# First attention of a two-layer language model: the steps at which the routing work runs, a third score bank, and one bank instead of two for chunks, products and keys

## The chip, the cores and the metric

One core of one Trainium2 chip runs the whole kernel. Its engines run on their own and meet at semaphores: TensorE (PE in the profile, its weight loads PEld), VectorE (DVE), ScalarE (ACT), GpSimd (POOL) and SyncE (SP, which issues DMAs). The metric is the device time of one execution in microseconds (us), lower is better. Every kernel computes in fp32 unless a name says otherwise.

## The reference, cut to what matters

The model embeds 8 sequences of 512 tokens, and then runs two layers of attention and feed-forward. The change lies in the phase that computes the first attention and the routing of the first feed-forward:

```python
# attention, 32 heads of 16, every 4 heads share keys and values
probs = softmax(where(causal, q @ k.T / 4, -inf));  out = probs @ v
h = h + (out.reshape(B, S, 512) @ weight_quant(wo).T)
...
# h = h + ffn(layernorm(h)), and the ffn normalises once more
xf = layernorm(layernorm(h)) * gamma + beta
best_cluster = argmax(sign(xf) @ cluster_sigs.T)
tile_idx = argmax(where(in_cluster, sign(xf) @ tile_sigs.T, -inf))   # one of 64 tiles of 8 features
x_slice = take_along_axis(xf, DIMS[tile_idx])                       # 8 numbers of each token
tile_min, tile_max = the least and greatest x_slice number of all tokens of each tile
```

The later phases look these up, run the second attention, and the mixture of 8 experts.

## The kernel before, in words

The kernel is a chain of phases: `phase_project` (a_), `phase_attend` (c_), `phase_lookup` (l_), `phase_mix` (b_), `phase_three` (m_). Each has its own tiles. The change touches `phase_attend` alone, which runs from 383 to 1439 us of the span.

**Steps.** Each engine runs one unrolled program over steps s. A group is 4 heads of one sequence, and its 4 x 512 x 512 lower triangle of scores is cut into 11 units (`PER`), one a step: four of 512 columns, four of 384, two of 2 x 256 and one of 4 x 128. So a sequence has 8 groups or 88 steps, and the phase 704. At step s PE makes the transposed scores of the unit of step s - 20 (`transposed`, L250, for the exponentials of ACT), and then the scores of its own unit (`scores`, L228 and L231), of which DVE takes the row maxima (`row_max`, L307). The scores of unit x lie in bank `at.s_banks[x % len(at.s_banks)]`, and they wait for the row maxima of unit `x - len(at.s_banks)`:

```python
after(pe, at.max, seq, at.units, x - len(at.s_banks) + 1, set_count(at))
```

The transposed scores use banks 2 and 3, the row maxima's transpose bank 4, the attention output 5. Banks 6 (`CHUNK_BANK`) and 7 (`PRODUCT_BANK`) hold the routing work.

**Events.** All other work hangs on steps. An event with number n that belongs to group g runs at step 11 g + 10 + n, behind that step's units in program order (`group_done`). Its place in a group of steps is therefore p = (10 + n) mod 11. PE's own lumps are `products` at p0 (the probabilities times the values, L268), the transpose of the maxima at p1 (L239) and of the output at p3 (L276). DVE's own are `max_low` at p3 (L311) and `norm` at p4 (L317, L324). No engine passes an instruction that waits, so the numbers are the schedule.

**Routing events.** Every second group a chunk of 128 features of the attention output is transposed (L1191, p6), rounded by ACT and its remainder taken by DVE (`lower`, L1063, p8). The others hang on the last group of a sequence q (`at_last`, `at_tile`), and run while PE is already on sequence q + 1: four `product`s (L1204) with `take_product` (L1069), the statistics (L1081), `centre` (L1104) with POOL's add (L988), statistics again (L1085), `scale` (L1111) with POOL's two operations (L992, L994), ACT's sign (L1036), four `turn_sign` (L1216) with ACT's copy (L1042), `keys` (L1223), `take_key`, `greatest`, `choose`, then four `pick` (L1130) and four `gather` (L1135), and the extremes of the tiles (`find_ends` to `best`, L1139 to L1161). In what follows **round k** (0 to 7) is the stretch of steps from one p0 to the next, counted so that the products of a sequence begin at p9 of round 2, and an event with number n lies in round (7 + (10 + n) div 11) mod 8.

Of the kernel before, what the change touches and what calls it, by code (L numbers as in the profile page):

```python
# [852 lines left out]
def phase_attend(nc, carried, keep, a, scratch):  # L853

    with ExitStack() as ctx:
        signals = []
        CHUNK, CHUNK_HI, CHUNK_LO = (LAG + n for n in (9, 10, 11))
        PRODUCT, PRODUCT_TAKEN = [LAG + 12 + 4 * t for t in range(NT)], [LAG + 15 + 4 * t for t in range(NT)]
        STATS, AGGR = [n + 2 for n in PRODUCT_TAKEN], PRODUCT_TAKEN[-1] + 4
        CENTRE = AGGR + 4  # L860
        AGAIN, AGAIN_AGGR = [CENTRE + 4 + 2 * t for t in range(NT)], CENTRE + 13
        SCALED = [AGAIN_AGGR + 4 + t for t in range(NT)]
        AFFINE = [n + 2 for n in SCALED]
        SIGN = [AFFINE[0] + 4 + 2 * t for t in range(NT)]
        H_STORE, H_LOAD = AGAIN_AGGR, SCALED[-1] + 6
        SIGN_TURN, SIGN_TAKEN = [SIGN[-1] + 4 + 3 * t for t in range(NT)], [SIGN[-1] + 6 + 3 * t for t in range(NT)]
        KEY = SIGN_TAKEN[-1] + 2
        KEYED, KEY_MAX, CHOSEN = KEY + 2, KEY + 4, KEY + 6
        PICK, PICKED = [KEY + 8 + t for t in range(NT)], [KEY + 13 + t for t in range(NT)]
        ENDS, SPREAD_ENDS, FOLD, BEST = KEY + 18, KEY + 20, KEY + 23, KEY + 25  # L870
        assert KEYED < PRODUCT[0] + H0 // 4 * PER
# [4 lines left out]
        def sem(name):  # L876
# [4 lines left out]
        at = Attention(nc, ctx, sem, "at", H0, DH0, True, scratch["q0"], scratch["k0"], carried["sp"], carried["pool"],  # L881
                       ((0, 1), (2, 3), 4, 5, None), BEST + 1, B)
        at.buffers(sb, "at")
        CHUNK_BANK, PRODUCT_BANK = 6, 7
        square, wo, wscale, ssign = (keep[n] for n in ("square", "wo", "wscale", "ssign"))
# [73 lines left out]
        with nc.Block() as block:  # L959
# [15 lines left out]
            def _(pool):  # L975
# [14 lines left out]
                def affine(q, t):  # L990
# [5 lines left out]
                attend_pool(pool, at, whole,  # L996
                            [(AGGR + 1, at_last(inverse(0)))] + [(CENTRE + 1 + 2 * t, at_tile(add_centred, t)) for t in range(NT)]
                            + [(AGAIN_AGGR + 1, at_last(inverse(1)))] + [(AFFINE[t], at_tile(affine, t)) for t in range(NT)])

# [50 lines left out]
            def _(dve):  # L1050
# [71 lines left out]
                def choose(q):  # L1122
                    dve.wait_ge(kmax_ready, q + 1)
                    dve.tensor_tensor(keep["onehot"][:, tiles(q)], key[:], kmax[:].unsqueeze(2).to_broadcast([P, NT, NTILE]),
                                      ALU.is_equal).then_inc(chosen, 1)

                def pick(q, t):
                    dve.wait_ge(chosen, q + 1)
                    dve.wait_ge(affine_done, q * NT + t + 1)
                    dve.tensor_tensor(picked[:, t].rearrange("p (n s) -> p n s", s=SLICE), xf[:, t].rearrange("p (n s) -> p n s", s=SLICE),  # L1130
                                      keep["onehot"][:, q * NT + t].unsqueeze(2).to_broadcast([P, NTILE, SLICE]), ALU.mult).then_inc(pick_ready, 1)
# [6 lines left out]
                def find_ends(q):  # L1138
                    dve.tensor_scalar(pen[:], keep["onehot"][:, tiles(q)], 1.0, BIG, ALU.subtract, ALU.mult)  # L1139
                    dve.wait_ge(picked_ready, q * NT + NT)  # L1140
                    dve.tensor_reduce(ends[:, 0], keep["slice"][:, tiles(q)], AX.X, ALU.max)
                    dve.tensor_reduce(ends[:, 1], keep["slice"][:, tiles(q)], AX.X, ALU.min, negate=True).then_inc(ends_ready, 1)

                def spread_ends(q):
                    dve.wait_ge(ends_ready, q + 1)
                    for e in range(2):
                        dve.tensor_tensor(cand[:, e], keep["onehot"][:, tiles(q)], ends[:, e].unsqueeze(2).to_broadcast([P, NT, NTILE]),
                                          ALU.mult).then_inc(cand_ready, 1)
                    for e in range(2):
                        dve.wait_ge(cand_ready, q * 4 + e + 1)  # L1150
                        dve.tensor_tensor(cand[:, e], cand[:, e], pen[:], ALU.add).then_inc(cand_ready, 1)

                def fold(q):
                    dve.wait_ge(cand_ready, q * 4 + 4)
                    for e in range(2):
                        last = dve.tensor_reduce(cmax[:, e], cand[:, e].rearrange("p t n -> p n t"), AX.X, ALU.max)
                    last.then_inc(fold_ready, 1)

                def best(q):
                    dve.wait_ge(fold_ready, q * 2 + 2)  # L1160
                    dve.tensor_tensor(keep["best"][:], keep["best"][:], cmax[:], ALU.max).then_inc(fold_ready, 1)  # L1161
# [3 lines left out]
                           + [(STATS[t], at_tile(first_stats, t)) for t in range(NT)]  # L1165
                           + [(AGGR, at_last(aggregate(0))), (AGGR + 1, at_last(variance(0)))]
                           + [(CENTRE + t, at_tile(centre, t)) for t in range(NT)]
                           + [(AGAIN[t], at_tile(second_stats, t)) for t in range(NT)]
                           + [(AGAIN_AGGR, at_last(aggregate(1))), (AGAIN_AGGR + 1, at_last(variance(1)))]
                           + [(SCALED[t], at_tile(scale, t)) for t in range(NT)]  # L1170
                           + [(KEYED, at_last(take_key)), (KEY_MAX, at_last(greatest)), (CHOSEN, at_last(choose))]
                           + [(PICK[t], at_tile(pick, t)) for t in range(NT)]
                           + [(PICKED[t], at_tile(gather, t)) for t in range(NT)]
                           + [(ENDS, at_last(find_ends)), (SPREAD_ENDS, at_last(spread_ends)), (FOLD, at_last(fold)), (BEST, at_last(best))])

            @block.tensor
            def _(pe):
# [6 lines left out]
                def turn_chunk(g):  # L1184
                    if g % 2:
                        c = g // 2
                        pe.wait_ge(at.normed, g + 1)
                        if c > 0:
                            pe.wait_ge(olo_ready, c)
                        for t in range(NT):  # L1190
                            last = pe.transpose(ps[CHUNK_BANK][:, t * P:(t + 1) * P], x[:, t, c % NT * P:(c % NT + 1) * P], ident)  # L1191
                        last.then_inc(o_t, 1)

                def product(q, t):
                    n = q * NT + t
                    if t == 0:
                        pe.wait_ge(olo_ready, n + NT)
                        if q > 0:
                            pe.wait_ge(key_ready, q)
                    else:  # L1200
                        pe.wait_ge(h_done, n)
# [6 lines left out]
                def turn_sign(q, c):  # L1208
                    n = q * NT + c
                    if c == 0:  # L1210
                        pe.wait_ge(h_done, n + NT)
                        pe.wait_ge(sign_ready, n + NT)
                    else:
                        pe.wait_ge(sign_taken, n)
# [1217 lines left out]
```

## Time and profile before

| | us |
|---|---|
| median of 3 runs (lowest, highest) | 3363.05 (3358.96, 3365.48) |
| the profiled execution | 3362.48, of which its span 3360.7 |
| attention of one sequence with routing, 631.6 to 757.9 us | 126.3 |
| a group of heads without routing, 480.6 to 490.9 us | 10.3 |

The profiled execution is 0.6 us under the median, so its rows can be read as those of a usual run. The granted clock (PEclk) is a share of TensorE's full speed: 1.00 is 2.4 GHz, 0.50 is 1.2 GHz, the only two levels it has, and a number between them is their mix over the stretch.

### The profile page before, as it was taken

The numbers are of one execution on the slowest core, as the hardware profiler recorded it, in microseconds if no ns is written. First come the engines' busy times: TensorE is split into PE (matmuls) and PEld (weight loads), VectorE is DVE, ScalarE is ACT, GpSimd is POOL, SyncE is SP. The second block draws the span as 40 slices with busy tenths as digits, with TensorE's granted clock in tenths as the row PEclk, the third lists the DMA queues.
The fourth block names the chain that finished last, engine by engine and source line by source line (L and its number), as shares of the span: only waits on it lengthen the run. The fifth ranks groups of instructions, "written<-read, shape, count | busy, mean of one in ns | idle before, by whom it ended". The sixth has DMA issues, their size and how long they took to land. (4 is left out here: it accounts for less than half of the span.)

```text
span 3360.7 us, 43893 instructions
## 1 busy us (share of the span) xinstructions
PE 2797.7 (83%) x14520; PEld 1695.6 (50%) x14520; DVE 1790.1 (53%) x3340; ACT 963.9 (29%) x1971; POOL 928.4 (28%) x1480
## 2 busy tenths in 40 slices
PE   4667498888888888539898959999998698999998
PEld 3555255555555555314444435555554686665443
DVE  4444576766666666338787744444442584332223
ACT  2322164444444444201111113333432102222000
POOL 1110034244244244325454402222221002221222
PEclk8788598988988988769899959999998679999998
DMA  3223322122122121022343364455450624433343
GB/s 114 109 110 125 67 56 59 35 69 59 34 69 59 34 69 44 13 103 88 113 150 113 125 173 111 125 150 133 114 138 26 257 76 151 131 127 107 109 141 113
DMA packets 145672, 336.13 MB, mean 100 GB/s; under 512 B 22409, under 2 KB 34889, under 8 KB 135122
## 3 DMA queue, kind: packets, MB, share of 16 engines
q1 hardware_dynamic: 124370, 249.92, 25.3%
q0 software_dynamic: 11904, 37.76, 3.9%
q10 hardware_dynamic: 9216, 46.14, 3.8%
q8 instruction: 100, 1.64, 0.2%
q14 instruction: 82, 0.67, 0.1%
HBM read 195.85 MB, written 136.31 MB: 99 GB/s over the span
## 5 line engine op out<-in xcount | busy, mean ns | idle before, releaser
L307 DVE TENSOR_REDUCE c_at_mx<-c_ps 128x1 f32<-128x512 f32 (+3 forms) x704 | 438.8, 636 | 308.1 <-PE c_ps L231 304.3
L366 ACT ACTIVATE c_at_pt<-c_ps 128x512 f32<-128x512 f32 (+1 forms) x704 | 389.0, 559 | 517.5 <-PE c_ps L250 515.6
L351 POOL TENSOR_SCALAR_AFFINE_SELECT c_at_pt<-c_at_pt 128x128 f32<-128x128 f32 (+2 forms) x704 | 246.0, 354 | 657.0 <-ACT c_at_pt L366 655.2
L307 DVE TENSOR_REDUCE b_at_mx<-b_ps 128x1 f32<-128x512 f32 (+3 forms) x352 | 219.7, 640 | 312.8 <-PE b_ps L231 312.0
L231 PE MATMUL c_ps<-c_at_k,c_at_q 96*128 96x512 f32 (+3 forms) x1024 | 372.6, 418 | 0.0
L1582 PE MATMUL l_ps<-l_wqkv,l_xt 128*128 128x512 f32 x768 | 353.0, 612 | 5.4 <-ACT l_xt L1414 5.4
L250 PE MATMUL c_ps<-c_at_q,c_at_k 98*128 98x512 f32 (+1 forms) x704 | 314.0, 447 | 13.6 <-DMA c_at_q<-c_at_mxl 11.9
L366 ACT ACTIVATE b_at_pt<-b_ps 128x512 f32<-128x512 f32 (+1 forms) x352 | 195.3, 560 | 368.6 <-PE b_ps L254 358.9
L228 PE MATMUL c_ps<-c_mask_b,c_ident_b 128*128 128x128 bf16 (+2 forms) x704 | 191.7, 272 | 106.5 <-DVE c_at_mx L307 56.3
L351 POOL TENSOR_SCALAR_AFFINE_SELECT b_at_pt<-b_at_pt 128x128 f32<-128x128 f32 (+2 forms) x352 | 125.6, 358 | 514.2 <-ACT b_at_pt L366 514.0
L1582 PEld LDWEIGHTS l_ps<-l_wqkv,l_xt 128*128 128x128 f32 x768 | 146.3, 196 | 178.5 <-issue 164.5
L231 PEld LDWEIGHTS c_ps<-c_at_k,c_at_q 96*128 96x128 f32 x1024 | 204.9, 223 | 2.7
L228 PEld LDWEIGHTS c_ps<-c_mask_b,c_ident_b 128*128 128x128 bf16 x704 | 71.1, 101 | 264.2 <-DVE c_at_mx L307 142.9
L254 PE MATMUL b_ps<-b_at_q,b_at_k 98*128 98x256 f32 (+3 forms) x512 | 171.3, 388 | 25.9 <-DMA b_at_q<-b_at_mxl 24.1
L231 PE MATMUL b_ps<-b_at_k,b_at_q 96*128 96x256 f32 (+3 forms) x512 | 186.2, 418 | 0.0
L268 PE MATMUL c_ps<-c_at_pt,c_v 128*32 128x512 f32 (+3 forms) x2048 | 182.8, 505 | 2.8 <-POOL c_at_pt L351 2.3
L250 PEld LDWEIGHTS c_ps<-c_at_q,c_at_k 98*128 98x128 f32 x704 | 144.2, 205 | 47.6 <-DMA c_at_q<-c_at_mxl 14.4
L1382 POOL TENSOR_TENSOR l_qk_sin<-l_qk,l_rope 128x512 f32<-128x512 f32 x64 | 111.8, 1767 | 186.0 <-DVE l_qk L1497 186.0
L1960 POOL DMA_INDIRECT m_x<-xs,m_rows x72 | 68.9, 957 | 252.0 <-PE m_ps L2261 208.6
L2269 PE MATMUL m_ps<-m_w,m_h 128*128 x576 | 137.8, 383 | 0.0
L2286 PE MATMUL m_ps<-m_w,m_hid 128*128 x288 | 135.3, 593 | 0.0
L1973 POOL DMA_INDIRECT m_x<-ye,m_pos x64 | 71.5, 1117 | 225.5 <-DVE m_h L2192 181.5
(299 smaller groups left out, 4908.1 us busy)
## 6 DMA issues: line engine op xcount, KB each, us to landing
c_at_q<-q SPq DMA_DIRECT2D x192, 128.0 KB, 3.3
b_at_q<-q SPq DMA_DIRECT2D x96, 256.0 KB, 5.1
b_at_k<-k SPq DMA_DIRECT2D x96, 256.0 KB, 5.7
ye<-m_ye SPq DMA_DIRECT2D x72, 256.0 KB, 2.0
m_h<-h SPq DMA_DIRECT2D x16, 1024.0 KB, 7.3
h<-a_built SPq DMA_DIRECT2D x8, 1024.0 KB, 3.8
q<-a_qh SPq DMA_DIRECT2D x32, 256.0 KB, 2.0
q<-a_ql SPq DMA_DIRECT2D x32, 256.0 KB, 2.3
```

Source lines behind the costliest of these rows:

```text
L228: pe.matmul(diagonal, ident_b, mask_b.unsqueeze(1).to_broadcast([P, len(heads), P]), start=True, stop=False, skip_group_check=True)
L231: last = pe.matmul(bank[:, m * w:(m + 1) * w], at.q[g % 4][0:ROWS_MAX, j, i * P:w], at.k[g % 4][0:ROWS_MAX, 0 if at.shared else j, 0:w], s ...
L250: last = pe.matmul(bank[:, 0:len(heads) * w].rearrange("p (j c) -> p j c", j=len(heads)), at.k[g % 4][:, 0, keys], at.q[g % 4][:, heads[0] ...
L254: last = pe.matmul(bank[:, m * w:(m + 1) * w], at.k[g % 4][:, j, keys], at.q[g % 4][:, j, n * P:], start=True, stop=True)
L268: last = pe.matmul(ps[bank][j * 32:(j + 1) * 32, n * P:], stat, at.pt[:, slot, j % size * w:(j % size + 1) * w], start=(n == 0), stop=(n = ...
L307: dve.tensor_reduce(to, of, AX.X, ALU.max, negate=True).then_inc(at.max, 1)
L351: pool.affine_select(diagonal, diagonal, [[0, len(heads)], [1, P]], ALU.is_ge, 0.0, base=0, channel_multiplier=-1).then_inc(at.kept, 1)
L366: act.activation(at.pt[:, x % RING, 0:w], ps[at.t_banks[x % len(at.t_banks)]][:, 0:w], ACT.Exp).then_inc(at.probs, 1)
L1382: pool.tensor_tensor(dst[:, :, half], src[:, :, 1 - half], rope[:, 1, t, half * 16:(half + 1) * 16].unsqueeze(1).to_broadcast([P, 2 * H1, ...
L1582: last = pe.matmul(ps[UNIT_BANKS[i % 4]][:], xt[s % 2][:, c, t * P:(t + 1) * P], wqkv[:, c, n * D:(n + 1) * D], start=(c == 0), stop=(c == ...
L2269: last = pe.matmul(ps[HID_BANKS[i % 2]][:, 0:HID], xgt[i % 2][:, c * P:(c + 1) * P], w1[:, c, ds(e * HID, HID)], start=(c == 0), stop=(c = ...
L2286: last = pe.matmul(ps[YE_BANKS[i % 2]][:], hid[i % 2][:, m * P:(m + 1) * P], w2[:, ds(e * 2 + m, 1)].rearrange("p a n -> p (a n)"), start= ...
```

## The change

Three score banks, 0, 1 and 7, take the place of two. Bank 6 now holds chunks, products, turned signs and keys; for that, PE waits at three more places (the first chunk of a sequence for the last product taken, the last chunk for the keys taken, the first `turn_sign` for the chunks' remainders). The numbers of the events are a table written by hand. `pen` becomes an event of its own (`others`), and `spread_ends` and `fold` are cut in two.

```diff
-        PRODUCT, PRODUCT_TAKEN = [LAG + 12 + 4 * t for t in range(NT)], [LAG + 15 + 4 * t for t in range(NT)]
-        STATS, AGGR = [n + 2 for n in PRODUCT_TAKEN], PRODUCT_TAKEN[-1] + 4
-        CENTRE = AGGR + 4
-        AGAIN, AGAIN_AGGR = [CENTRE + 4 + 2 * t for t in range(NT)], CENTRE + 13
-        SCALED = [AGAIN_AGGR + 4 + t for t in range(NT)]
-        AFFINE = [n + 2 for n in SCALED]
-        SIGN = [AFFINE[0] + 4 + 2 * t for t in range(NT)]
-        H_STORE, H_LOAD = AGAIN_AGGR, SCALED[-1] + 6
-        SIGN_TURN, SIGN_TAKEN = [SIGN[-1] + 4 + 3 * t for t in range(NT)], [SIGN[-1] + 6 + 3 * t for t in range(NT)]
-        KEY = SIGN_TAKEN[-1] + 2
-        KEYED, KEY_MAX, CHOSEN = KEY + 2, KEY + 4, KEY + 6
-        PICK, PICKED = [KEY + 8 + t for t in range(NT)], [KEY + 13 + t for t in range(NT)]
-        ENDS, SPREAD_ENDS, FOLD, BEST = KEY + 18, KEY + 20, KEY + 23, KEY + 25
+        PRODUCT, PRODUCT_TAKEN = (32, 36, 40, 44), (33, 37, 41, 45)
+        STATS, AGGR = (34, 38, 45, 47), 49
+        CENTRE, CENTRED = (52, 54, 56, 56), (53, 55, 57, 58)
+        AGAIN, AGAIN_AGGR = (63, 65, 67, 67), 69
+        SCALED, AFFINE, SIGN = (72, 74, 78, 78), (73, 76, 79, 82), (77, 80, 83, 86)
+        H_STORE, H_LOAD = 64, 82
+        SIGN_TURN, SIGN_TAKEN, KEY = (97, 99, 101, 103), (98, 100, 102, 104), 106
+        KEYED, KEY_MAX, CHOSEN, PICK = 107, 109, 111, (111, 111, 122, 122)
+        PICKED, ENDS, SPREAD_ENDS, KEEP_ENDS, FOLD, BEST = (177, 177, 188, 188), 190, (193, 194), (196, 197), (201, 203), 205
...
-                       ((0, 1), (2, 3), 4, 5, None), BEST + 1, B)
+                       ((0, 1, 7), (2, 3), 4, 5, None), BEST + 1, B)
         at.buffers(sb, "at")
-        CHUNK_BANK, PRODUCT_BANK = 6, 7
+        CHUNK_BANK = PRODUCT_BANK = 6
...
+                def others(q):
+                    dve.wait_ge(chosen, q + 1)
+                    dve.tensor_scalar(pen[:], keep["onehot"][:, tiles(q)], 1.0, BIG, ALU.subtract, ALU.mult).then_inc(others_ready, 1)
...
                 def find_ends(q):
-                    dve.tensor_scalar(pen[:], keep["onehot"][:, tiles(q)], 1.0, BIG, ALU.subtract, ALU.mult)
...
-                def spread_ends(q):
+                def spread_ends(q, e):
                     dve.wait_ge(ends_ready, q + 1)
-                    for e in range(2):
-                        dve.tensor_tensor(cand[:, e], keep["onehot"][:, tiles(q)], ends[:, e].unsqueeze(2).to_broadcast([P, NT, NTILE]),
-                                          ALU.mult).then_inc(cand_ready, 1)
-                    for e in range(2):
-                        dve.wait_ge(cand_ready, q * 4 + e + 1)
-                        dve.tensor_tensor(cand[:, e], cand[:, e], pen[:], ALU.add).then_inc(cand_ready, 1)
-
-                def fold(q):
-                    dve.wait_ge(cand_ready, q * 4 + 4)
-                    for e in range(2):
-                        last = dve.tensor_reduce(cmax[:, e], cand[:, e].rearrange("p t n -> p n t"), AX.X, ALU.max)
-                    last.then_inc(fold_ready, 1)
+                    dve.tensor_tensor(cand[:, e], keep["onehot"][:, tiles(q)], ends[:, e].unsqueeze(2).to_broadcast([P, NT, NTILE]),
+                                      ALU.mult).then_inc(cand_ready, 1)
+
+                def keep_ends(q, e):
+                    dve.wait_ge(others_ready, q + 1)
+                    dve.wait_ge(cand_ready, q * 4 + e + 1)
+                    dve.tensor_tensor(cand[:, e], cand[:, e], pen[:], ALU.add).then_inc(cand_ready, 1)
+
+                def fold(q, e):
+                    dve.wait_ge(cand_ready, q * 4 + 3 + e)
+                    dve.tensor_reduce(cmax[:, e], cand[:, e].rearrange("p t n -> p n t"), AX.X, ALU.max).then_inc(fold_ready, 1)
 
                 def best(q):
-                    dve.wait_ge(fold_ready, q * 2 + 2)
+                    dve.wait_ge(fold_ready, q * 3 + 3)
...
-                           + [(PICKED[t], at_tile(gather, t)) for t in range(NT)]
-                           + [(ENDS, at_last(find_ends)), (SPREAD_ENDS, at_last(spread_ends)), (FOLD, at_last(fold)), (BEST, at_last(best))])
+                           + [(PICKED[t], at_tile(gather, t)) for t in range(NT)] + [(ENDS, at_last(find_ends))]
+                           + [(SPREAD_ENDS[e], at_tile(spread_ends, e)) for e in range(2)]
+                           + [(KEEP_ENDS[e], at_tile(keep_ends, e)) for e in range(2)]
+                           + [(FOLD[e], at_tile(fold, e)) for e in range(2)] + [(BEST, at_last(best))])
...
                             pe.wait_ge(olo_ready, c)
+                        if c % NT == 0 and c > 0:
+                            pe.wait_ge(h_done, c)
+                        if c % NT == NT - 1 and c > NT:
+                            pe.wait_ge(key_ready, c // NT)
...
                     if t == 0:
                         pe.wait_ge(olo_ready, n + NT)
-                        if q > 0:
-                            pe.wait_ge(key_ready, q)
...
                     if c == 0:
-                        pe.wait_ge(h_done, n + NT)
                         pe.wait_ge(sign_ready, n + NT)
+                        pe.wait_ge(olo_ready, n + NT if q + 1 == B else n + 2 * NT - 1)
```

On DVE, the four gathers of a sequence. Before, a piece around p3 of round 2 (`keep_slice` is what a gather writes, `c_at_mx` what a row maximum writes, `c_ol` is the chunk's remainder; `c_ps` with a number is the bank):

```order
L307 TENSOR_REDUCE c_at_mx<-c_ps1 128x1
L311 TENSOR_TENSOR c_at_mxl1<-c_ps4,c_at_mxh1 16x128
L1135 TENSOR_REDUCE keep_slice<-c_picked 128x8
L307 TENSOR_REDUCE c_at_mx<-c_ps0 128x1
L317 RECIPROCAL c_at_rs<-c_ps5 128x16
L324 TENSOR_TENSOR c_x<-c_ps5,c_at_rs 128x4x64
L1135 TENSOR_REDUCE keep_slice<-c_picked 128x8
L307 TENSOR_REDUCE c_at_mx<-c_ps1 128x1
L1135 TENSOR_REDUCE keep_slice<-c_picked 128x8
L307 TENSOR_REDUCE c_at_mx<-c_ps0 128x1
L1135 TENSOR_REDUCE keep_slice<-c_picked 128x8
```

Of the change, a piece from p10 of the round ahead of round 0 to p2 of round 0:

```order
L307 TENSOR_REDUCE c_at_mx<-c_ps7 128x4
L307 TENSOR_REDUCE c_at_mx<-c_ps0 128x1
L1136 TENSOR_REDUCE keep_slice<-c_picked 128x8 x2
L307 TENSOR_REDUCE c_at_mx<-c_ps1 128x1
L307 TENSOR_REDUCE c_at_mx<-c_ps7 128x1
L307 TENSOR_REDUCE c_at_mx<-c_ps0 128x1
L311 TENSOR_TENSOR c_at_mxl1<-c_ps4,c_at_mxh1 16x128
```

The gathers moved from between single row maxima (p3, p4, p5, p6) to two at p0 of round 0 and two at p0 of round 1, where PE has `products`.

On PE, the first `turn_sign` of a sequence (reads `c_sign`). Before, at p10 of round 7, five rows:

```order
L228 MATMUL c_ps1<-c_mask_b,c_ident_b 128x512
L231 MATMUL c_ps1<-c_at_k3,c_at_q3 128x128 x4
L1216 MATMUL c_ps7<-keep_square,c_sign 128x128 x4
L250 MATMUL c_ps2<-c_at_q2,c_at_k2 128x512
L228 MATMUL c_ps0<-c_mask_b,c_ident_b 128x128
```

Of the change, p6 to p8 of round 0, in bank 6 and behind a chunk's transposes (reads `c_x`):

```order
L1196 MATMUL c_ps6<-keep_square,c_x 128x128 x4
L250 MATMUL c_ps3<-c_at_q2,c_at_k2 128x512
L228 MATMUL c_ps0<-c_mask_b,c_ident_b 128x128
L231 MATMUL c_ps0<-c_at_k0,c_at_q0 128x384
L250 MATMUL c_ps2<-c_at_q2,c_at_k2 128x512
L228 MATMUL c_ps1<-c_mask_b,c_ident_b 128x2x128
L231 MATMUL c_ps1<-c_at_k0,c_at_q0 128x256 x2
L1219 MATMUL c_ps6<-keep_square,c_sign 128x128 x4
```

It moved behind p8, two steps behind the chunk in the same bank; DVE's remainder of that chunk also stands at p8, and now comes ahead of it.

On DVE at round 5, of the change, the `centre` of tiles 2 and 3 (`c_centred`), which before stood one a step at p0, p1 and p2:

```order
L307 TENSOR_REDUCE c_at_mx<-c_ps7 128x4
L307 TENSOR_REDUCE c_at_mx<-c_ps0 128x1
L1101 TENSOR_SCALAR c_centred<-c_h,c_mv0,c_r0 128x512 x2
L307 TENSOR_REDUCE c_at_mx<-c_ps1 128x1
L307 TENSOR_REDUCE c_at_mx<-c_ps7 128x1
```

Two now stand together behind the row maxima of p0.

## Rows read from the trace of the kernel before

**Rows 1.** Six stretches (us from : to), each engine's busy time and clock

```profile
core 0: us, PE busy (x) PEld busy (x) DVE busy (x) ACT busy (x) POOL busy (x), PEclk, DMA share, GB/s
491.00:1353.50 862.50, 751.46 (x4740) 454.60 (x4744) 572.45 (x1124) 393.56 (x799) 329.10 (x703) 0.89 0.21 53
631.60:757.90 126.30, 110.05 (x697) 66.29 (x696) 85.34 (x168) 57.28 (x117) 47.57 (x102) 0.89 0.22 54
469.60:480.60 11.00, 10.82 (x80) 6.58 (x79) 8.12 (x16) 6.82 (x15) 3.74 (x11) 1.00 0.23 49
480.60:490.90 10.30, 9.93 (x76) 6.07 (x75) 7.46 (x15) 6.44 (x14) 3.75 (x11) 1.00 0.24 48
745.50:749.50 4.00, 2.05 (x10) 1.10 (x10) 3.96 (x7) 1.78 (x4) 1.10 (x3) 0.99 0.02 4
749.50:756.30 6.80, 5.60 (x15) 4.08 (x16) 4.19 (x10) 1.09 (x2) 0.93 (x2) 0.50 0.35 75
```

**Rows 2.** What PE waited for, 491 to 1353.5 us: total us, times, longest us

```profile
PE c_ps L228 <- DVE c_at_mx L307: 54.9, 101, 1.4
PE c_ps L1204 <- DVE c_h L1069: 19.0, 21, 1.5
PE c_ps L1216 <- ACT c_sign_t L1042: 14.5, 21, 1.4
PE c_ps L250 <- DMA c_at_q<-c_at_mxl: 11.9, 9, 1.9
...
PE c_ps L1204 <- DVE c_ol L1063: 2.8, 7, 0.6
```

**Rows 3.** DVE and PE in order of time, round 2

```profile
746.96 1.11 DVE L1135 TENSOR_REDUCE keep_slice<-c_picked 128x8 f32<-128x512 f32 x1
...
748.46 1.12 DVE L1135 TENSOR_REDUCE keep_slice<-c_picked 128x8 f32<-128x512 f32 x1
...
748.60 0.23 PE L228 MATMUL c_ps<-c_mask_b,c_ident_b 128*128 128x128 bf16 x1 [0.60 <-DVE c_at_mx L307]
...
750.10 0.39 PE L228 MATMUL c_ps<-c_mask_b,c_ident_b 128*128 128x256 bf16 x1 [0.81 <-DVE c_at_mx L307]
```

**Rows 4.** PE in order of time: a product, a turned sign, the keys

```profile
715.51 0.66 PE L1216 MATMUL c_ps<-keep_square,c_sign 128*128 128x128 f32 x4 [0.72 <-ACT c_sign_t L1042]
...
727.81 3.68 PE L1223 MATMUL c_ps<-c_weigh,c_sign_t 128*128 128x64 f32 x32
731.30 0.42 PE L250 MATMUL c_ps<-c_at_q,c_at_k 98*128 98x384 f32 x1
...
762.51 0.50 PE L1204 MATMUL c_ps<-keep_wo,c_oh 128*128 128x512 f32 x1 [0.79 <-DVE c_h L1069]
...
764.49 0.34 PE L250 MATMUL c_ps<-c_at_q,c_at_k 98*128 98x384 f32 x1
```

**Rows 5.** DVE and POOL in order of time, round 5

```profile
668.28 0.54 DVE L1104 TENSOR_SCALAR c_centred<-c_h,c_mv,c_r 128x512 f32<-128x512 f32 x1
...
669.27 1.27 POOL L988 TENSOR_TENSOR c_h<-c_h,c_centred 128x512 f32<-128x512 f32 x1
669.34 1.49 DVE L1104 TENSOR_SCALAR c_centred<-c_h,c_mv,c_r 128x512 f32<-128x512 f32 x1
```

**Rows 6.** DVE by line and shape, one sequence

```profile
L1135 DVE TENSOR_REDUCE keep_slice<-c_picked 128x8 f32<-128x512 f32 x4 | 4.4, 1099 | 0.0
...
L1111 DVE TENSOR_SCALAR c_xf<-c_h,c_mv,c_r 128x512 f32<-128x512 f32 x4 | 3.5, 865 | 0.0
...
L1069 DVE SCALAR_TENSOR_TENSOR c_h<-c_ps,keep_wscale,c_h 128x512 f32<-128x512 f32 x4 | 3.0, 742 | 0.0
...
L1085 DVE BATCH_NORM_STATS2 c_stats<-c_h 128x6 f32<-128x512 f32 x4 | 2.7, 681 | 0.0
```

**Rows 7.** PE and DVE after the last group of heads

```profile
1377.01 0.50 PE L1204 MATMUL c_ps<-keep_wo,c_oh 128*128 128x512 f32 x1 [2.88 <-DVE c_ol L1063]
...
1427.92 0.42 DVE L1115 TENSOR_TENSOR c_key<-c_ps,c_small 128x256 f32<-128x256 f32 x1 [22.65 <-PE c_ps L1223]
```

More of the change, by code:

```diff
@@ L938, in phase_attend @@
         chosen = sem("chosen")
+        others_ready = sem("others_ready")
         pick_ready = sem("pick_ready")
@@ L996, in _ @@
                 attend_pool(pool, at, whole,
-                            [(AGGR + 1, at_last(inverse(0)))] + [(CENTRE + 1 + 2 * t, at_tile(add_centred, t)) for t in range(NT)]
+                            [(AGGR + 1, at_last(inverse(0)))] + [(CENTRED[t], at_tile(add_centred, t)) for t in range(NT)]
                             + [(AGAIN_AGGR + 1, at_last(inverse(1)))] + [(AFFINE[t], at_tile(affine, t)) for t in range(NT)])
@@ L1165, in _ @@
                            + [(STATS[t], at_tile(first_stats, t)) for t in range(NT)]
-                           + [(AGGR, at_last(aggregate(0))), (AGGR + 1, at_last(variance(0)))]
-                           + [(CENTRE + t, at_tile(centre, t)) for t in range(NT)]
+                           + [(AGGR, at_last(aggregate(0))), (AGGR, at_last(variance(0)))]
+                           + [(CENTRE[t], at_tile(centre, t)) for t in range(NT)]
                            + [(AGAIN[t], at_tile(second_stats, t)) for t in range(NT)]
-                           + [(AGAIN_AGGR, at_last(aggregate(1))), (AGAIN_AGGR + 1, at_last(variance(1)))]
+                           + [(AGAIN_AGGR, at_last(aggregate(1))), (AGAIN_AGGR, at_last(variance(1)))]
                            + [(SCALED[t], at_tile(scale, t)) for t in range(NT)]
-                           + [(KEYED, at_last(take_key)), (KEY_MAX, at_last(greatest)), (CHOSEN, at_last(choose))]
+                           + [(KEYED, at_last(take_key)), (KEY_MAX, at_last(greatest)), (CHOSEN, at_last(choose)), (CHOSEN, at_last(others))]
                            + [(PICK[t], at_tile(pick, t)) for t in range(NT)]
-                           + [(PICKED[t], at_tile(gather, t)) for t in range(NT)]
-                           + [(ENDS, at_last(find_ends)), (SPREAD_ENDS, at_last(spread_ends)), (FOLD, at_last(fold)), (BEST, at_last(best))])
+                           + [(PICKED[t], at_tile(gather, t)) for t in range(NT)] + [(ENDS, at_last(find_ends))]
+                           + [(SPREAD_ENDS[e], at_tile(spread_ends, e)) for e in range(2)]
+                           + [(KEEP_ENDS[e], at_tile(keep_ends, e)) for e in range(2)]
+                           + [(FOLD[e], at_tile(fold, e)) for e in range(2)] + [(BEST, at_last(best))])
             @block.tensor
```

## The prediction

> **What bounds the kernel now.** I read the busy time and clock of stretches first. From 491 to 1353.5 us the attention phase carries routing work: 862.5 us, or 862.5 / 126.3 = 6.83 sequences. PE is busy 751.5 us of it and DVE only 572.5, so PE leads; yet PE idles 111.0 us, and its granted clock is 0.89 [rows 1]. At two levels, 1.2 and 2.4 GHz, 0.89 means that 22% of the time, 190 us, ran at 1.2 GHz; PE's work there took twice as long as it need, so up to 95 us are lost. What is left, 862.5 - 111 - 95 = 656.5 us, is 96.1 us a sequence. The work counted the other way agrees: two clean groups at full clock keep PE busy 10.82 and 9.93 us, the longer one with a chunk [rows 1], so eight are 83.0; four products of about 1.98 (762.51 to 764.49), keys of 3.49 (727.81 to 731.30) and four turned signs of some 0.4 net of their overlap [rows 4] add 13.0. 96.0. So of 126.3 us a sequence, 30 are stalls and slow clock, and those are what this change can reach.
>
> Then the waits of PE. The row maxima are the largest: 54.9 us in 101 waits, 8.0 a sequence. The products wait 19.0 us for `take_product`, the turned signs 14.5 for ACT's copy, a DMA of maxima takes 11.9, the first product waits 2.8 for the chunk's remainder [rows 2]. The order of time shows how a row-max wait arises: a gather of 1.11 us stands between two row maxima, and with two banks PE's next scores wait 0.60, 0.81 us and so on [rows 3]. It also shows what brings the clock down: in 745.5 to 749.5 us PE works 2.05 us of 4.0 at a clock of 0.99, and the next 6.8 us are granted 0.50 [rows 1]. A cluster of stalls is paid twice.
>
> **The change part by part.** *The third bank.* Scores wait for the row maxima three units back. PE makes one unit in (9.93 - 2.3) / 11 = 0.7 us, where 9.93 is the clean group [rows 1] and 2.3 my estimate of its values' products (32 matmuls). So DVE may be one operation of some 0.7 us later than before. Operations behind p0 are free up to about 2.3 us, the length of PE's lump: two gathers 2.2, two statistics 1.4 [rows 6]. What stands elsewhere, without a lump of PE to cover it, less 0.7 us per round, and less 0.4 where a chunk is turned, I count so from the new table: round 2 two folds and `best`, 1.5 - 0.7 = 0.8; round 4 statistics 0.68, the aggregation some 0.8, a `centre` 0.54, 2.0 - 1.1 = 0.9; round 5 two statistics, 1.4 - 0.7 = 0.7; round 6 aggregation, a `scale` of 0.54 and a slow one of 1.4, 2.7 - 1.1 = 1.6; round 7 about 0.5 from the two `scale` at its p0. The folds and aggregations are estimates by the shorter rows of DVE. That is 4.5; DVE's operations overlap a little, so I take 4.0 a sequence. Bounds are 0 (all of it absorbed) and the 8.0 of now. 54.9 becomes 27: **28 saved**.
>
> *take_product* moves from the step ahead of the next product to three steps ahead or behind p0. Its 0.74 us [rows 6] then lies beside PE's steps, and the 19.0 us [rows 2] go: **19 saved** (bounds 10 and 19, since round 3 also holds picks and statistics).
>
> *Turned signs.* Copy and turn stay one step apart as before (0.72 in the row [rows 4]), but between the second and third stands PE's p0 lump: two waits of three stay, 14.5 becomes 9.5. **5 saved**.
>
> *One bank for chunk, product and sign.* The first `turn_sign` now stands at p8 of round 0 and waits for DVE's remainder of the chunk, which is placed at p8 too, behind the row maximum of the very scores that PE has just issued. PE is idle from the end of those scores until a row maximum and a remainder, some 0.7 each like the 0.68 of DVE's other 512-column rows [rows 6], are done: 1.4 us. Queued behind it are scores, and so DVE. **Costs 6.83 x 1.4 = 9.6**; bounds 5 (a part of it spares a row-max wait) and 17 (DVE one operation late). The first product waits for a remainder as before, but now at full clock and with DVE behind from the folds: **costs 3** more (bounds 0 and 7). The waits for products and keys taken are met a round ahead and cost nothing.
>
> *centre and scale.* DVE's `centre` took 0.54 us, and 1.49 when POOL's add of 1.27 us had started 0.07 us ahead of it; 669.27 + 1.27 = 670.54, and DVE ended 0.3 after that [rows 5]. `scale` has a mean of 0.865 [rows 6]. Two `centre` now stand at p0, where POOL's add of p10 is over; one or two `scale` still follow POOL's two operations. I count 2 us less of DVE's time a sequence, in the 4.0 above already. The Trainium skill, SBUF — State Buffer, section Who interferes with whom, says that GpSimd and such an instruction of VectorE exclude each other and the later one waits for the whole of the earlier; the trace agrees. Were each of the four second-half operations caught behind a whole POOL add, a rule that speaks against pairing them, DVE would lose 4 x 0.95 us a sequence, of which some 2 us would reach PE and take 14 us off the gain.
>
> *Idle in all*: 111 - 28 - 19 - 5 + 9.6 + 3 = 71.6 us, 39.4 less.
>
> *The clock.* In proportion to the idle time the 95 us become 61. The clusters of round 2 (four gathers) and 5, the deepest, are broken up, and it takes clusters to lose the clock [rows 1]; I take 50. **45 saved** (bounds 0 and 80).
>
> *Before and after the stretch.* Up to 491 us the groups without routing wait about 0.3 us each on row maxima: 1.5 saved. In the tail the first product waits 2.88 us for a remainder behind gathers of the sequence before [rows 7]; those move into the 22.65 us in which DVE waits for the keys: some 1.5 saved. But the folds of that sequence now run between `choose` and the last picks: 1.4 lost. The other phases are not touched.
>
> Sum: 39.4 + 45 + 1.5 + 0.1 = 86. From the profiled execution, 3362.5 - 86 = 3276.5 us, and 0.6 more to stand with the median: **3277**.
>
> **The rivals.** *A. The stalls nearly vanish* (0.20). If DVE's extra operations are all absorbed, idle is 12 (DMA) + 9.5 + 9.6 + 6 = 37, 74 less, and the clock loses 25, 70 less: 3362.5 - 146 = 3217. For it: DVE is busy 85 of 126 us a sequence [rows 1], much less than the 96 that PE needs. Against: it would be 85 of 102, with work placed in bursts.
>
> *B. The clock does not come back* (0.15). The spells at 1.2 GHz follow clusters, and round 0's new wait and rounds 6 and 7 form new ones. Then only 41 are gained: 3321.
>
> *C. DVE becomes the bound, or the third bank buys nothing* (0.05): row-max waits stay, product waits turn into them: within 0.2%, 3361.
>
> *D. Slower, by the shared bank* (0.05). The remainder's wait stands in round 0 ahead of a turned sign, and in round 2 ahead of a product. If DVE is two operations late at both, each waits 2.9 us, and if each brings down the clock as the stall at 745.5 us did, 6.8 us at 1.2 GHz cost 3.4: 12.6 us a sequence, 86 in all, which eats the gain. Beyond 6.3 us at each of the two places it is slower; with 7.0, 3372. Against: DVE has the free lump of p0 eight steps ahead in each.
>
> **How the numbers follow.** The forecast has 0.55. The range must leave out 2 in 10: C and D and the outer part of A. From 3210 to 3328. A measurement of this kernel tells about 0.2%, 7 us, from no change. Faster by more: 0.55 + 0.20 + 0.15 = 0.90, with C 0.04 within and D with the rest of C 0.06 slower.
>
> **What would show it.** A sequence of some 113 us in place of 126.3; row-max waits of some 27 us between the first products and the last group; no product waiting for `take_product`; a wait of the first turned sign for `c_ol` of 1 to 2 us once a sequence but for the last; gathers in pairs beside PE's 32 matmuls; PEclk near 0.94. Wrong would be the forecast if PEclk stays at 0.89, if DVE's remainder arrives much later than 1.4 us, or if row-max waits stay above 45 us.

## The result, and the profile after

The changed kernel takes 3222.68 us, median of 4 runs (3219.95 to 3226.37); the kernel before took 3363.38 beside it. The ratio is 0.958, 95% interval 0.957 to 0.960: faster by 4.2%, 140.7 us. The forecast was 3277 in a range of 3210 to 3328, so the way and the range held, and the size was 86 of 141.

Stretches of the profile after, as in [rows 1]. The first runs from the first product to the group that there ended at 1353.5 us, the third and fourth are two groups without routing, the last is what follows a stall in round 7:

```profile
core 0: us, PE busy (x) PEld busy (x) DVE busy (x) ACT busy (x) POOL busy (x), PEclk, DMA share, GB/s
485.40:1217.10 731.70, 676.27 (x4732) 433.57 (x4728) 565.40 (x1116) 390.38 (x796) 327.25 (x703) 0.96 0.26 63
607.70:713.70 106.00, 98.54 (x700) 63.52 (x704) 84.54 (x169) 56.89 (x117) 47.34 (x102) 0.97 0.27 64
464.40:475.20 10.80, 10.61 (x83) 6.57 (x79) 7.97 (x16) 6.74 (x15) 3.74 (x11) 1.00 0.23 45
475.20:485.40 10.20, 10.05 (x79) 6.23 (x83) 7.39 (x15) 6.54 (x14) 3.79 (x11) 1.00 0.23 48
773.00:777.30 4.30, 4.30 (x17) 2.85 (x21) 1.39 (x3) 1.79 (x3) 1.05 (x3) 0.50 0.39 76
```

The stretch that took 862.5 us takes 731.7, so 131 of the 137 us that the span lost came from it (the first products of values start 3.1 us earlier, at 412.0, and the groups without routing take 2.5 us less). A sequence takes 106.0 us in place of 126.3. PE's idle time is 55.4 us in place of 111.0, and a clock of 0.96 means 8% at 1.2 GHz, a loss of at most 29 us in place of 95 (0.96 is rounded; it is 26 to 33). 731.7 - 55.4 - 29 = 647 us of work at full clock against 656.5 before: 9 us less, a little more than the rounding of the two clocks covers (some 8). The gain is thus 56 us of stalls and 66 us of clock; the last 9 us are rounding, or waits that the profile counts as busy time (e1 below shows such waits).

PE's waits in the same stretch (total us, times, longest), to set beside [rows 2]:

```profile
PE c_ps L250 <- DMA c_at_q<-c_at_mxl: 18.6, 11, 3.1
PE c_ps L1196 <- DVE c_x L324: 12.2, 19, 0.8
PE c_ps L1219 <- DVE c_ol L1060: 10.3, 7, 1.5
PE c_ps L250 <- ACT c_at_pt L366: 4.7, 15, 0.5
PE c_ps L1207 <- DVE c_ol L1060: 4.1, 6, 0.7
PE c_ps L1219 <- ACT c_sign_t L1039: 0.8, 1, 0.8
```

No wait of scores for row maxima is left, and none of products for `take_product`. The wait of turned signs for ACT's copies is 0.8 us. Other waits grew: the DMA of maxima from 11.9 to 18.6, the chunk for `norm`'s output from 3.3 us to 12.2, `transposed` for ACT's exponentials from 0.5 to 4.7, and the first product for the chunk's remainder from 2.8 to 4.1. New is the one of the first turned sign for the chunk's remainder, 10.3 us in 7 waits, 1.47 each.

PE and DVE around p0 of round 0, where two gathers now stand (`c_ps<-c_at_pt,c_v` is the values' product), to set beside [rows 3]:

```profile
685.22 2.36 PE L268 MATMUL c_ps<-c_at_pt,c_v 128*32 128x512 f32 x32
685.39 0.69 DVE L307 TENSOR_REDUCE c_at_mx<-c_ps 128x1 f32<-128x512 f32 x1 [0.62 <-PE c_ps L231]
...
686.00 2.11 DVE L1136 TENSOR_REDUCE keep_slice<-c_picked 128x8 f32<-128x512 f32 x2
...
687.51 0.50 PE L250 MATMUL c_ps<-c_at_q,c_at_k 98*128 98x512 f32 x1
...
688.41 0.69 DVE L307 TENSOR_REDUCE c_at_mx<-c_ps 128x1 f32<-128x512 f32 x1 [0.30 <-PE c_ps L231]
```

The gathers end at 688.11, 2.1 us long, and PE's values' products take 2.36. DVE then waits 0.30 us for the next scores, so it is ahead again; before, the same gathers made PE wait 0.60 and 0.81 us one after the other.

### The profile page after: what moved, and what is told of

Same layout as the page of the kernel before. It is cut to its first block and busy times, and to the rows that moved or that the text cites. A ratio compares the mean times of both kernels' runs of the same rounds, so it can differ in the third digit from the quotient of the medians.

```text
span 3223.5 us, 43903 instructions
## 1 busy us (share of the span) xinstructions
PE 2710.5 (84%) x14520; PEld 1669.0 (52%) x14520; DVE 1786.2 (55%) x3340; ACT 962.4 (30%) x1971; POOL 925.3 (29%) x1480
## 5 line engine op out<-in xcount | busy, mean ns | idle before, releaser
L307 DVE TENSOR_REDUCE c_at_mx<-c_ps 128x1 f32<-128x512 f32 (+3 forms) x704 | 430.8, 636 | 183.1 <-PE c_ps L231 181.5
L231 PE MATMUL c_ps<-c_at_k,c_at_q 96*128 96x512 f32 (+3 forms) x1024 | 356.3, 402 | 0.0
L250 PE MATMUL c_ps<-c_at_q,c_at_k 98*128 98x512 f32 (+1 forms) x704 | 312.0, 444 | 27.1 <-DMA c_at_q<-c_at_mxl 19.6
L231 PEld LDWEIGHTS c_ps<-c_at_k,c_at_q 96*128 96x128 f32 x1024 | 196.2, 213 | 2.4
L250 PEld LDWEIGHTS c_ps<-c_at_q,c_at_k 98*128 98x128 f32 x704 | 137.6, 196 | 72.8 <-DMA c_at_q<-c_at_mxl 25.4
L268 PE MATMUL c_ps<-c_at_pt,c_v 128*32 128x512 f32 (+3 forms) x2048 | 164.4, 464 | 3.9 <-POOL c_at_pt L351 2.0
```

The lines of the kernel that those rows point to most:

```text
L231: last = pe.matmul(bank[:, m * w:(m + 1) * w], at.q[g % 4][0:ROWS_MAX, j, i * P:w], at.k[g % 4][0:ROWS_MAX, 0 if at.shared else j, 0:w], s ...
L250: last = pe.matmul(bank[:, 0:len(heads) * w].rearrange("p (j c) -> p j c", j=len(heads)), at.k[g % 4][:, 0, keys], at.q[g % 4][:, heads[0] ...
L268: last = pe.matmul(ps[bank][j * 32:(j + 1) * 32, n * P:], stat, at.pt[:, slot, j % size * w:(j % size + 1) * w], start=(n == 0), stop=(n = ...
L307: dve.tensor_reduce(to, of, AX.X, ALU.max, negate=True).then_inc(at.max, 1)
```

## The experiments

All times are medians of 4 or more runs. Each kernel ran beside the kernel before on its chip, and the ratio to that is what is compared; where a difference is told in us, it is that of the ratios times 3363. Waits and clocks of the experiments are those of 485 to 1150 us of each profile, in which a faster kernel gets further. In that stretch the kernel before has

```profile
PE c_ps L228 <- DVE c_at_mx L307: 41.2, 75, 1.4
PE c_ps L1204 <- DVE c_h L1069: 15.8, 17, 1.5
...
485.00:1150.00 665.00, 581.10 (x3670) 353.47 (x3669) 445.94 (x875) 301.98 (x612) 247.47 (x537) 0.89 0.22 53
```

and the change

```profile
PE c_ps L250 <- DMA c_at_q<-c_at_mxl: 16.6, 10, 3.1
PE c_ps L1196 <- DVE c_x L324: 11.0, 17, 0.8
...
485.00:1150.00 665.00, 616.90 (x4337) 397.47 (x4335) 515.93 (x1019) 352.56 (x719) 289.88 (x631) 0.96 0.27 63
```

| kernel | us | ratio (95%) |
|---|---|---|
| the change | 3222.7 | 0.958 (0.957 to 0.960) |
| e1, two banks | 3246.4 | 0.966 (0.964 to 0.968) |
| e2, gathers back in round 2 | 3255.2 | 0.969 (0.968 to 0.971) |
| e3, old places, three banks | 3325.6 | 0.990 (0.989 to 0.992) |
| e10, old places, two banks | 3361.5 | 1.001 (1.000 to 1.002) |
| e6, products taken late | 3262.1 | 0.971 (0.970 to 0.973) |
| e9, centre and scale at old places | 3251.2 | 0.968 (0.965 to 0.971) |
| e5, load of h later | 3195.1 | 0.951 (0.949 to 0.952) |
| e4, signs later | 3216.7 | 0.958 (0.956 to 0.960) |
| e7, chunks, first product and signs later | 3204.1 | 0.955 (0.953 to 0.957) |
| e8, all of them later | 3170.5 | 0.945 (0.943 to 0.946) |

My theory was the prediction's: bank and places share the stall that goes, and the clock follows. The rivals: the third bank alone does it; the places alone do it.

**e1.** The change, with two score banks.

```diff
-                       ((0, 1, 7), (2, 3), 4, 5, None), BEST + 1, B)
+                       ((0, 1), (2, 3), 4, 5, None), BEST + 1, B)
```

> The change with two score banks (0 and 1) in place of three; bank 7 stays empty, all places as in the change. If the third bank is what removed the 54.9 us of row-max waits, they come back for the statistics, centre, scale, picks and aggregations that stand outside p0: over 25 us of row-max waits, a clock of about 0.92 in the sequences, and 3270 to 3300 us. If the new places alone removed them (the gathers beside PE's values' products), the time stays within 15 us of the change's 3223.

26 us slower than the change: less than the 47 to 77 of the bank alone, more than the 15 of the places alone. PE's waits and the clock:

```profile
PE c_ps L228 <- DVE c_at_mx L307: 12.5, 46, 0.4
...
PE c_ps L1196 <- DVE c_x L324: 2.6, 16, 0.2
...
core 0: us, PE busy (x) PEld busy (x) DVE busy (x) ACT busy (x) POOL busy (x), PEclk, DMA share, GB/s
485.00:1150.00 665.00, 614.48 (x4242) 381.38 (x4241) 507.36 (x995) 347.22 (x707) 284.81 (x621) 0.96 0.27 62
```

12.5 us of row-max waits in 46 short ones (0.4 at most); the kernel before has 41.2 there. The clock is the change's. So the places alone take away two thirds of those listed waits, and the clock does not fall where stalls are short and apart. The chunk waits 2.6 us for `c_x`, against 11.0 in the change over that stretch: part of what the third bank removes comes back one wait further on.

The listed waits do not explain the 26 us: PE idles 50.5 us here and 48.1 in the change. Counted over six sequences, from keys to keys (591.0 to 1247.4 us here, 587.3 to 1225.2 in the change), a sequence takes 109.4 us against 106.3, of which only 0.7 are idle time and 2.3 are time counted as busy. They stand behind `transposed` (L250): from its start to the start of the next scores PE takes 29.4 us a sequence here, 23.7 in the change. Only 2.1 of these 5.7 us are in the list, since a wait that ends within the time that the profile gives to the `transposed` ahead of it is not listed. That these too are waits for row maxima is read from the order of time: 29 of 85 such scores a sequence start within 0.12 us of a row maximum's end here, 7 in the change. A list of waits is thus a lower bound for what two banks cost.

**e3 and e10.** The old numbers (signs and keys excepted) with three banks, and with two.

```diff
-        PRODUCT, PRODUCT_TAKEN = (32, 36, 40, 44), (33, 37, 41, 45)
-        STATS, AGGR = (34, 38, 45, 47), 49
+        PRODUCT, PRODUCT_TAKEN = (32, 36, 40, 44), (35, 39, 43, 47)
+        STATS, AGGR = (37, 41, 45, 49), 51
...
-        CENTRE, CENTRED = (52, 54, 56, 56), (53, 55, 57, 58)
+        CENTRE, CENTRED = (55, 56, 57, 58), (56, 58, 60, 62)
...
-        PICKED, ENDS, SPREAD_ENDS, KEEP_ENDS, FOLD, BEST = (177, 177, 188, 188), 190, (193, 194), (196, 197), (201, 203), 205
+        PICKED, ENDS, SPREAD_ENDS, KEEP_ENDS, FOLD, BEST = (114, 115, 116, 117), 119, (121, 121), (121, 121), (124, 124), 126
```

The diff is cut: second statistics, `scale`, the transfers of h and the picks go back too, and e10 also has the banks (0, 1).

> The change's three banks and shared bank with the event numbers of the kernel before, but for turned signs and keys, which must keep the change's numbers to share the bank. If the third bank gives most of the 140 us, this is at 3255 or below; if the places give most, above 3300. My first theory splits them about equally: 3275, with the 19 us of waits for take_product back and the clock at about 0.93.

> The kernel of old places with two score banks in place of three, bank 7 empty: the kernel before but for the shared bank and the later signs. In the new places the third bank was worth 24 us. If it is worth more where single operations stand between row maxima, as my count in the prediction has it, 3325.6 becomes 3355 to 3380; if the banks are worth the same anywhere, 3350. Against 3357 to 3363 of the kernel before it also gives the net cost of the shared bank with its later signs, which I take for 0 to 10 us.

PE's waits and the clock of e3:

```profile
PE c_ps L1207 <- DVE c_h L1066: 20.3, 18, 1.9
PE c_ps L1196 <- DVE c_x L324: 15.8, 16, 1.8
PE c_ps L228 <- DVE c_at_mx L307: 14.4, 30, 0.9
...
485.00:1150.00 665.00, 584.88 (x3786) 370.25 (x3776) 460.31 (x903) 309.76 (x630) 255.97 (x553) 0.89 0.22 54
```

And of e10:

```profile
PE c_ps L228 <- DVE c_at_mx L307: 38.1, 74, 1.4
...
PE c_ps L1219 <- DVE c_ol L1060: 7.4, 5, 1.5
...
PE c_ps L1196 <- DVE c_x L324: 1.8, 11, 0.2
...
485.00:1150.00 665.00, 587.77 (x3666) 356.79 (x3666) 447.75 (x872) 299.74 (x611) 248.22 (x535) 0.88 0.22 53
```

With three banks in the old places the clock stays at 0.89 and 33 of the 140 us are gained; my even split was wrong, and so was the rival that the bank does it alone. The third bank takes 23.7 us from the listed row-max waits there (38.1 to 14.4), and 14.0 of them come back as waits of the chunk for `c_x` (1.8 to 15.8). e10 stands at the kernel before (1.001), so the shared bank and the later signs cost next to nothing net: the new 7.4 us for `c_ol` stand against 9.3 us of waits of signs for ACT in the kernel before, which e10 does not have. The third bank is worth 1.001 - 0.990, 37 us, in the old places and 26 in the new; the places are worth 118 us with two banks (e10 to e1) and 107 with three (e3 to the change). The difference of these two, 11 us, is no more than the intervals allow, so whether the bank is worth more in the old places stays open.

**e2, e6, e9.** The places apart, three banks kept: gathers and all behind them back in one go, the takes and first statistics back, and `centre` to `scale` with POOL's, ACT's and the transfers of h back.

```diff
e2
...
-        PICKED, ENDS, SPREAD_ENDS, KEEP_ENDS, FOLD, BEST = (177, 177, 188, 188), 190, (193, 194), (196, 197), (201, 203), 205
+        PICKED, ENDS, SPREAD_ENDS, KEEP_ENDS, FOLD, BEST = (114, 115, 116, 117), 119, (121, 121), (121, 121), (124, 124), 126
e6
-        PRODUCT, PRODUCT_TAKEN = (32, 36, 40, 44), (33, 37, 41, 45)
+        PRODUCT, PRODUCT_TAKEN = (32, 36, 40, 44), (35, 39, 43, 47)
-        STATS, AGGR = (34, 38, 45, 47), 49
+        STATS, AGGR = (37, 41, 45, 49), 50
e9
...
-        SCALED, AFFINE, SIGN = (72, 74, 78, 78), (73, 76, 79, 82), (77, 80, 83, 86)
-        H_STORE, H_LOAD = 64, 82
+        SCALED, AFFINE, SIGN = (72, 73, 74, 75), (74, 75, 76, 77), (78, 80, 82, 84)
+        H_STORE, H_LOAD = 68, 81
```

> The change with picks, gathers and the tile extremes back in one go (gathers at p3 to p6 of round 2, the extremes behind them), three banks kept. If a cluster of DVE work costs stalls and then clock even with three banks, round 2 gets 3 us of idle time and a spell at 1.2 GHz of about 6.8 us: 7 x (3 + 3) = 40 us more, 3260 to 3270. If the third bank absorbs them, under 10 us more: 3223 to 3233.

> The change with take_product and the first statistics back at the numbers of the kernel before (takes at p1, p5, p9 of round 3, one step ahead of the next product), third bank kept. If what the old numbers cost was the one step between take and product, waits of products for c_h return, 2.7 us a sequence and 19 in all, and with the clock 25 to 45 us more: 3250 to 3265. If the picks and gathers in between caused them, they stay small and the time is 3223 to 3232.

> The change with centre, second statistics, scale, POOL's affine, ACT's sign and the two transfers of h at the numbers of the kernel before; products, gathers and signs as in the change, three banks. The old places cost 102 us in all with three banks (3325.6 against 3222.7), of which the takes were 39 and the gathers 32. If the costs of the parts add, this part is the rest, 31 us: 3250 to 3258. If the third bank absorbs single operations of 0.5 to 1.5 us at p0 to p2, it is under 10 us: 3223 to 3233, and the parts do not add.

They cost 36, 44 and 32 us: 112 together, against the 107 that all the places cost at once. The parts add, within what the intervals tell. Each part is a group of places, and e9 also puts the load of h back by one step, which by itself makes one wait shorter (see e5). Waits and clock of e2, of e6 and of e9:

```profile
PE c_ps L1196 <- DVE c_x L324: 16.3, 17, 1.8
...
PE c_ps L1207 <- DVE c_ol L1060: 8.3, 6, 1.8
...
PE c_ps L228 <- DVE c_at_mx L307: 1.2, 5, 0.2
...
485.00:1150.00 665.00, 604.05 (x4162) 388.73 (x4160) 494.42 (x978) 339.20 (x692) 284.94 (x609) 0.94 0.26 61
```

```profile
PE c_ps L1207 <- DVE c_h L1066: 20.0, 18, 1.7
...
485.00:1150.00 665.00, 597.36 (x4089) 379.94 (x4093) 483.74 (x960) 334.39 (x682) 279.39 (x602) 0.94 0.27 61
```

```profile
PE c_ps L228 <- DVE c_at_mx L307: 11.3, 19, 0.9
...
PE c_ps L250 <- DMA c_at_q<-c_at_mxl: 7.7, 8, 1.6
...
485.00:1150.00 665.00, 611.68 (x4173) 389.09 (x4173) 498.78 (x975) 340.35 (x695) 280.15 (x611) 0.93 0.25 62
```

In e2 row-max waits are 1.2 us: with three banks the scores no longer feel the gathers, but chunk and first product, which wait for DVE behind them, do (16.3 and 8.3 us), and the clock falls to 0.94. In e6 the products' waits for `c_h` are 20.0 us in 18, more than the 15.8 of the kernel before there. A third bank does nothing for them, since the product itself needs what DVE takes. In e9 row-max waits are back at 11.3 us though there are three banks, where second statistics, `centre` and `scale` stand one by one between row maxima again.

**e5.** The load of h from p4 to p9 of round 7.

```diff
-        H_STORE, H_LOAD = 64, 82
+        H_STORE, H_LOAD = 64, 87
```

> The change with the load of the next sequence's h (1 MB, issued by ACT) at p9 in place of p4 of round 7. If this transfer delays the 8 KB DMAs of the row maxima issued at p3, for which PE waits 2 to 3 us a sequence, and if that stall is what brings down the clock in rounds 7 and 0, PE's wait for the DMA falls from 18.6 to under 6 us and the half-speed spells (6.8 us a sequence) go: 717 us of sequences lose 13 + 20 us, 3190 us. If the transfer only happens to stand there, nothing changes: 3223.

26 us faster than the change. In the change ACT issues the 1 MB load just ahead of the 8 KB of row maxima from SP:

```profile
767.17 0.33 ACTq L1003 DMA_DIRECT2D c_h<-h  x1
...
767.44 0.51 SPq L210 DMA_DIRECT2D c_at_q<-c_at_mxh  x1
```

The landing of such a transfer by the groups of DMA issues (KB each, us to landing), first around this place, then over 485 to 1150 us:

```profile
c_at_q<-c_at_mxh SPq DMA_DIRECT2D x1, 8.0 KB, 4.8
...
c_at_q<-c_at_mxh SPq DMA_DIRECT2D x50, 8.0 KB, 1.8
```

4.8 us against a median of 1.8, and PE waits 2.26 us up to 772.91. The stretch behind it, 773.0 to 777.3, has a clock of 0.50 (above), and in all seven sequences this wait and such a spell stand together. The 1.47 us wait of the first turned sign is over at 788.1, and the clock stays full behind it, here and in five of the other six sequences:

```profile
788.10:794.90 6.80, 6.80 (x62) 4.36 (x62) 4.48 (x6) 3.33 (x7) 0.95 (x4) 1.00 0.40 75
```

In the kernel before the same pair stood further apart, 1.32 us in place of 0.27, as `H_LOAD` was 81 there and is 82 in the change:

```profile
827.50 0.33 ACTq L1006 DMA_DIRECT2D c_h<-h  x1
...
828.82 0.51 SPq L210 DMA_DIRECT2D c_at_q<-c_at_mxh  x1
```

The small transfer landed in 3.7 us there. The runs with the load at 81 have 3.2 to 9.1 us of DMA waits (the kernel before, e3, e10, e9), those with it at 82 have 16.0 to 19.1. So the change seems to have brought most of this stall about itself, by moving the load one step later; no run moves it by that one step alone.

Waits and clock of e5, with the load five steps later:

```profile
PE c_ps L250 <- ACT c_at_pt L366: 9.3, 18, 1.0
...
PE c_ps L250 <- DMA c_at_q<-c_at_mxl: 3.0, 5, 0.9
...
485.00:1150.00 665.00, 624.00 (x4540) 407.13 (x4528) 539.95 (x1068) 366.63 (x750) 305.06 (x661) 0.99 0.28 67
```

The DMA waits are 3.0 us where the change has 16.6, PE meets ACT instead (9.3 against 3.6 us), and the clock is 0.99. PE's idle time is 41.0 us against 48.1, so some 8 of the 26 us are waits and the rest is the clock. This was the stall that cost most of the clock. Half clock is left in e5 behind some of the 1.47 us waits of the first turned sign (at 771.1 and 1078.1), for 3.4 us each.

**e4, e7, e8.** Signs two steps later; then chunks and the first product one step later too; then with e5's load.

```diff
e4
-        SIGN_TURN, SIGN_TAKEN, KEY = (97, 99, 101, 103), (98, 100, 102, 104), 106
+        SIGN_TURN, SIGN_TAKEN, KEY = (99, 101, 103, 105), (100, 102, 104, 106), 108
...
e7, besides
-        CHUNK, CHUNK_HI, CHUNK_LO = (LAG + n for n in (9, 10, 11))
+        CHUNK, CHUNK_HI, CHUNK_LO = (LAG + n for n in (10, 11, 12))
-        PRODUCT, PRODUCT_TAKEN = (32, 36, 40, 44), (33, 37, 41, 45)
+        PRODUCT, PRODUCT_TAKEN = (33, 36, 40, 44), (34, 37, 41, 45)
```

> The change with the turned signs two steps later (p10 of round 0 and p1, p3, p5 of round 1, keys at p8), so that DVE's chunk remainder of p8 is over when the first comes. The wait of 1.47 us a sequence for c_ol should go, 10 us in all: 3213, and the signs' waits for ACT's copies stay small. If that wait only moves to the next thing PE lacks, nothing is gained: 3220 to 3225.

> As the run with signs later, and besides the chunks one step later (p7, p8, p9) and the first product too (p10 of round 2). If PE's 13 us of waits for c_x come from the chunk's place two steps behind norm, they go to under 4 us, and the time is 12 us under the run with signs later alone, near 3201. If they only show DVE's lag, which the next scores would then meet, the gain is under 4 us.

> The run before with the load of h at p9 of round 7 as well. If the gains add, 3195 less 22 = 3173 us. If TensorE's own work is the bound at full clock, 96.0 us a sequence, it ends at 3223 - 7 x 10 = 3153 at best.

e4's interval overlaps the change's, so a gain is not shown; its profile has no wait of signs for `c_ol`, and 2.2 us more for the DMA. e7 is 11 us below the change, with intervals that just touch. The waits for `c_x` are gone from its profile (11.0 in the change), and 3.6 us for `c_ol` are back, as the remainder moved with the chunk. e8 beats both kernels: 5.5% under the kernel before, 1.4% under the change. Its gain of 46 us does not differ from the sum of e5's and e7's, 37, by more than the intervals allow. The load of h alone is worth 35 us on top of e7, and 26 on top of the change. Its waits and clock:

```profile
PE c_ps L250 <- ACT c_at_pt L366: 9.4, 19, 1.0
PE c_ps L1207 <- DVE c_ol L1060: 4.9, 7, 0.8
...
PE c_ps L250 <- DMA c_at_q<-c_at_mxl: 2.9, 9, 0.7
...
485.00:1150.00 665.00, 633.37 (x4638) 414.16 (x4630) 551.26 (x1100) 378.24 (x773) 320.14 (x680) 1.00 0.29 67
```

PE is busy 633.4 of 665 us at full clock. What is left are 32 us of waits in pieces of 1.0 us at most, and these do not bring the clock down.

## Why the prediction was right in direction and small in size

- *PE bound, 30 of 126 us a sequence in reach.* Held. 106.0 now and 99.5 in e8 (596.7 us for six sequences), towards the 96.0 of work.
- *Row-max waits.* The failed step: "I take 4.0 a sequence. [...] 54.9 becomes 27". It became 0 in the list of waits. I charged each DVE operation away from p0 against a tolerance of one unit. e1 shows how far that was off: with two banks, and so no extra unit, the new places leave 12.5 us of listed waits in 665, 2.1 a sequence, less than my count with three (the list leaves out part of such waits, here as in the forecast's 54.9). e10 to e3 shows the bank's share in the old places: 38.1 to 14.4 us.
- *take_product, 19 saved.* Held: no such wait in the stretch, and e6 brings 20.0 us back.
- *Turned signs, 14.5 to 9.5.* Too little: 0.8. I take it that the signs now come where PE had been waiting for `c_ol` or has a lump behind it, and that ACT is done by then; no run separates the two.
- *New wait behind the shared bank, 9.6.* Measured 10.3, at 1.47 us each. The wait exists, but e4 gets next to nothing by removing it.
- *First product's remainder, 3 more.* Measured 4.1 in place of 2.8, 1.3 more.
- *Terms that the sum did not have.* The chunk's wait for `norm` (8.9 us more), the DMA's (6.7 more) and that for ACT's exponentials (4.2 more). For the chunk, a PE that no longer waits early reaches it sooner: 2.6 us with two banks (e1), 11.0 with three. For the DMA, the prediction had no term for the load of h, which the change moves one step later, to 0.27 us ahead of the maxima; e5 takes 13.6 us off by moving it away.
- *The clock, 45 saved of 95.* The other failed size: about 66. The reading that scattered stalls do not cost clock held: e8 idles 32 of 665 us in pieces of 1.0 us at most at a clock of 1.00, and e1 has the change's clock with 12.5 us of short row-max waits. What does cost it is not only a cluster: behind one wait of some 2 us a sequence PE ran at half clock, and in e5, without it, the clock is 0.99. I took the clock's loss nearly in proportion to my idle time, and my idle time was too high (71.6 against 55.4).
- *Port of DVE and POOL.* `centre` has a median of 0.544 us after, 0.858 before, and `scale` 0.874 against 0.640: the pairing at p0 freed the one and not the other. By the Trainium skill, SBUF — State Buffer, section Who interferes with whom, the later instruction waits for the whole of the earlier. A `scale` of 1.508 us that started 0.13 us behind a POOL operation of 1.352 ended 0.29 us behind it, like the `centre` in [rows 5]. One takes 0.54 us alone, so the traces show that DVE ends only behind POOL, and not that it does all of its work there. No run moved these alone.
- *Before and after the stretch.* The groups without routing take 10.2 in place of 10.3 and 10.8 in place of 11.0 us (1.5 forecast, 2.5 gained). The tail, from that stretch's end to the end of the last fold, is 87.1 us where it was 85.2. The folds of the sequence before stand between the last picks as foreseen, and the first product's wait fell from 2.88 to 1.40 us as foreseen, but the sum of the two was to be 0.1 us to the good; what took the other 2 us is open.

Rival A (stalls nearly vanish, 3217) came closest to the time. It had the row-max waits right, the turned signs' wrong (9.5 for 0.8), and both the DMA's and the chunk's wrong: its idle time was 37 us for 55.4. So its time, 3217 for 3223, is in part luck.

## What to carry to other kernels

Put an engine's side work where the engine that it feeds has its own long work, take a result some steps ahead of who needs its place, and read the order of both engines side by side for it. Here all the places were worth 107 to 118 us (gathers and what follows them 36, the takes 44, `centre` to `scale` with the transfers 32), and a spare bank 26 to 37. After every such change, look for the one long stall a period that is left, and see which small transfer is issued just behind a large one; a large one that the change moves by one step is part of the change. What a stall costs is its length and the slow clock that follows a long one or a cluster.

## What the runs showed of the hardware

Moving one 1 MB load by five steps took 26 us off, where the waits for the transfers that it delayed fell by 13.6. An 8 KB transfer landed in 4.8 us when issued 0.27 us behind the 1 MB one, in 3.7 us when 1.32 us behind it, and in 1.8 us at the median. 46 row-max waits of at most 0.4 us (e1) left the granted clock at 0.96, the same as without them, and 32 us of waits of at most 1.0 us (e8) left it at 1.00; one wait of 2 to 3 us a sequence was followed by spells at 1.2 GHz, and without it the clock stayed at 0.99 to 1.00.
